# The gated layer of a four-layer graph network: transposes by DMA, one whole step at a time, scaled state

### What does this kernel compute?

```python
h = relu(layernorm(x))
for _ in range(3):
    a = adj @ h                                # used for both a_in and a_out
    av = concatenate([a, a], axis=-1)
    z = sigmoid(av @ w3.T + w3_b + h @ u3.T + u3_b)
    r = sigmoid(av @ w4.T + w4_b + h @ u3.T + u3_b)
    hv = tanh(av @ w5.T + w5_b + (r * h) @ u5.T + u5_b)
    h = (1 - z) * h + z * hv
x = x + h
```

### Which lines change?

The gated layer is written anew. One slot is one step of one stream, and slots of the two streams alternate. The tiles inside a step (neighbour sums, gates, candidate) exist once instead of once for each stream. TensorE's order in a slot is: the state's product, the neighbour sums, the gates from the sums, the candidate from the sums, the candidate from the reset state. The f16 parts of the new state are transposed by DMA from SyncE (four transposes of 128x512 a slot, in two slots of three of a stream), and the first state of a group is transposed the same way in the other direction. TensorE transposes only the last state of a group. Both sigmoids become tanh of half the argument, with the state kept doubled at each step (2^t times) and the scales folded into the activations, u5 and the last addition. The kept part is one VectorE instruction, and GpSimd forms the low part of the new state and the f32 first state.

```diff
+PLAIN_SCALE = {"u5": 0.5}
...
+            for out in (k.bias_z, k.bias_r):
+                step(dve.tensor_scalar(out[:], out[:], 0.5, None, ALU.mult))
...
+        def slots(pairs, first, last):
+
+            for n in range(SLOTS):
+                if n == 0:
+                    before = None if first else Slot(pairs - 1, SLOTS - 1)
+                else:
+                    before = Slot(pairs, n - 1)
+                ended = before is not None and before.t == STEPS - 1
+                turns = before is not None and not ended
+                renews = ended and not (last and n == SLOTS - 1)
+                yield before if turns else None, before if renews else None, before if ended else None, before, Slot(pairs, n)
...
+        @block.sync
+        def _(sp):
+            def turn_rows(st, pairs):
+
+                for part, ready in ((HI, st.rows_hi), (LO, st.rows_lo)):
+                    for c in range(CHUNKS):
+                        sp.wait_ge(ready, pairs * CHUNKS + c + 1)
+                        settle(sp, st)
+                        sp.dma_start_transpose(st.hT[:, part, c, :].rearrange("p (b n) -> p b n", b=GROUP),
+                                               st.rows[:, part, c].rearrange("p b f -> p (b f)")).then_inc(st.hT_in, 16)
+
+            def turn_state(s):
+
+                for part, ready in ((HI, h_hi), (LO, h_lo)):
+                    for c in range(CHUNKS):
+                        sp.wait_ge(ready, s.pairs * 2 * CHUNKS * (STEPS - 1) + (s.t * 2 + s.j) * CHUNKS + c + 1)
+                        settle(sp, s.st)
+                        sp.dma_start_transpose(s.st.rows[:, part, c],
+                                               s.st.hT[:, part, c, :]).then_inc(s.st.rows_in[c], 16)
...
             def body(pairs, first, last):
+                for turning, renewed, ended, before, s in slots(pairs, first, last):
+                    if before is not None:
+                        scale_new(before, 0)
+                        update(before, 0)
+                        scale_new(before, 1)
+                    a_low(s, 0)
+                    a_low(s, 1)
+                    if before is not None:
+                        update(before, 1)
+                    if renewed:
+                        rows_low(renewed.st, renewed.pairs + 1)
+                    reset(s)
+                    keep(s)
+                    if s.t == 1 and not last:
+                        norm(s.st, pairs + 1)
+                    if s.t == 2 and s.j == 0 and not last:
+                        norm_apply(streams[0], pairs + 1)
+                        norm_apply(streams[1], pairs + 1)
+                    if ended:
+                        finish(ended.st, ended.pairs)
...
+            def h_low(s):
+                for c in range(CHUNKS):
+                    pool.wait_ge(h_hi, s.pairs * 2 * CHUNKS * (STEPS - 1) + (s.t * 2 + s.j) * CHUNKS + c + 1)
+                    pool.tensor_tensor(s.st.hT[:, LO, c, :], s.st.h[(s.t + 1) % 2][:, c, :], s.st.hT[:, HI, c, :],
+                                       ALU.subtract).then_inc(h_lo, 1)
...
             def body(pairs, first, last):
+                for turning, renewed, ended, before, s in slots(pairs, first, last):
+                    a_high(s)
+                    if turning:
+                        h_high(turning)
+                    if renewed:
+                        rows_high(renewed.st, renewed.pairs + 1)
+                    gates(s)
+                    candidate(s)
...
             def body(pairs, first, last):
-                for t in range(STEPS):
-                    q = pairs * STEPS + t
-                    for st in streams:
-                        if t > 0 or not first:
-                            turn(st, q, st.h[t % 2 if t else STEPS % 2])
-                        gate_from_h(st, pairs, q)
-                        neighbours(st, pairs, t)
-                    for st in streams:
-                        gates_from_a(st, q)
-                        candidate(st, q)
-                        if t == STEPS - 1 and not last:
-                            start(st, pairs + 1)
+                for turning, renewed, ended, before, s in slots(pairs, first, last):
+                    if s.t == 0 and not first:
+                        pe.wait_ge(s.st.x_ready, pairs * CHUNKS)
+                    gate_from_h(s)
+                    neighbours(s)
+                    gates_from_a(s)
+                    if ended:
+                        turn(ended)
+                    candidate_from_a(s)
+                    candidate_from_h(s)
```

More of the change, by code:

```diff
@@ L1014, in __init__ @@
[L1014 to L1056, removed]
-        streams = [Stream(j) for j in range(2)]
+                self.j = j
+                self.settled = sem(f"gru_settled{j}")
+                self.stats = sb(f"stats{j}", [P, GROUP, 6])
+                self.moments = sb(f"moments{j}", [P, GROUP, 2])
@@ new lines, in __init__ @@
+                self.var_eps = sb(f"var_eps{j}", [P, GROUP])
+                self.rstd = sb(f"rstd{j}", [P, GROUP])
+                self.normed = sb(f"normed{j}", [P, GROUP, FEATURES])
+                self.h = [sb(f"h{n}_{j}", [P, CHUNKS, TOKENS]) for n in range(2)]
+                self.hT = sb(f"hT{j}", [P, 2, CHUNKS, TOKENS], F16)
+                self.rows = sb(f"rows{j}", [P, 2, CHUNKS, GROUP, P], F16)
+                self.moments_ready = sem(f"gru_moments_ready{j}")
+                self.rstd_step = sem(f"gru_rstd_step{j}")
@@ new lines, in __init__ @@
+                self.normed_ready = sem(f"gru_normed_ready{j}")
+                self.rows_hi = sem(f"gru_rows_hi{j}")
+                self.rows_lo = sem(f"gru_rows_lo{j}")
+                self.hT_in = sem(f"gru_hT_in{j}")
+                self.rows_in = [sem(f"gru_rows_in{j}_{c}") for c in range(CHUNKS)]
+                self.first_ready = sem(f"gru_first_ready{j}")
+                self.turned = sem(f"gru_turned{j}")
+                self.x_ready = sem(f"gru_x_ready{j}")
+        streams = [Stream(j) for j in range(2)]
@@ new lines, in gated_layer @@
+        aT = sb("aT", [P, 2, CHUNKS, TOKENS], F16)
+        r = sb("r", [P, CHUNKS, TOKENS])
+        rh = sb("rh", [P, 2, CHUNKS, TOKENS], F16)
+        z = sb("z", [P, CHUNKS, TOKENS])
+        kept = sb("kept", [P, CHUNKS, TOKENS])
+        new = sb("new", [P, CHUNKS, TOKENS])
+        a_ps = ps("a_ps", [P, CHUNKS, TOKENS])
+        gate_ps = ps("gate_ps", [P, CHUNKS, TOKENS])
+        mix_ps = ps("mix_ps", [P, CHUNKS, TOKENS])
+        a_ready = sem("gru_a_ready")
+        a_hi = sem("gru_a_hi")
@@ new lines, in gated_layer @@
+        a_lo = sem("gru_a_lo")
+        r_sum = sem("gru_r_sum")
+        r_ready = sem("gru_r_ready")
+        rh_full = sem("gru_rh_full")
+        rh_hi = sem("gru_rh_hi")
+        rh_lo = sem("gru_rh_lo")
+        z_sum = sem("gru_z_sum")
+        z_ready = sem("gru_z_ready")
+        kept_ready = sem("gru_kept_ready")
+        new_sum = sem("gru_new_sum")
+        new_ready = sem("gru_new_ready")
+        scaled = sem("gru_scaled")
+        h_ready = sem("gru_h_ready")
+        h_hi = sem("gru_h_hi")
@@ L1059, in gated_layer @@
+        h_lo = sem("gru_h_lo")
         block = ctx.enter_context(nc.Block())
+        PAIRS = GROUPS // 2
+        SLOTS = 2 * STEPS
         def nodes(b):
@@ L1071, in pipeline, with body @@
         def pipeline(eng, body):
             body(0, True, False)
-            with eng.Fori(1, GROUPS // 2 - 1) as pairs:
+            with eng.Fori(1, PAIRS - 1) as pairs:
                 body(pairs, False, False)
-            body(GROUPS // 2 - 1, False, True)
+            body(PAIRS - 1, False, True)
+        @block.sync
[14 more added lines that the diff above has]
+                                               s.st.hT[:, part, c, :]).then_inc(s.st.rows_in[c], 16)
+            def body(pairs, first, last):
+                for turning, renewed, ended, before, s in slots(pairs, first, last):
+                    if turning:
+                        turn_state(turning)
+                    if renewed:
+                        turn_rows(renewed.st, renewed.pairs + 1)
+            for st in streams:
+                turn_rows(st, 0)
+            pipeline(sp, body)
@@ L1098, in norm_apply, with rows_low @@
                                       ALU.mult).then_inc(st.normed_ready, 1)
-            def start(st, pairs):
-                q = pairs * STEPS
+            def rows_low(st, pairs):
                 for c in range(CHUNKS):
-                    dve.wait_ge(st.h_hi, q * 2 + c + 1)
-                    dve.scalar_tensor_tensor(st.hT[:, LO, c, :], st.gate_ps[:, c, :], 0.0, st.hT[:, HI, c, :],
-                                             ALU.max, ALU.subtract).then_inc(st.h_lo, 1)
-                for c in range(CHUNKS):
[L1108 to L1111, removed]
@@ L1113, in finish @@
-            def finish(st, j, pairs):
-                g = pairs * 2 + j
```

(234 more changed lines are left out.)

119 lines of the change are left out of this document (39 added, 80 removed).

### What did one profiled run look like?

How to read it: one execution, slowest core, us unless ns; L and a number is a source line. 1 busy time by engine, 2 the same in 40 slices (tenths; PEclk the granted TensorE clock), 3 DMA queues, 4 the chain that set the end, 5 groups by cost and what they waited for, 6 DMA issues and landing times. The chain is left out here.

```text
span 1569.9 us, 30540 instructions
## 1 busy us (share of the span) xinstructions
PE 1319.0 (84%) x10534; PEld 840.1 (54%) x10534; DVE 1177.2 (75%) x2260; ACT 960.9 (61%) x1740; POOL 844.6 (54%) x843
## 2 busy tenths in 40 slices
PE   0777773789889889689999999999999999999476
PEld 0555552567677677545544555445554455544365
DVE  6789882689989988766766767667766677656797
ACT  1677664688888888455555555555555555555475
POOL 3366555699999999433243432424324342243585
PEclk9999896899999999889999999999999999999799
DMA  4410000232232222000000000000000000000023
GB/s 139 135 54 0 0 1 20 68 76 68 60 73 69 60 72 69 13 1 1 1 1 1 0 0 0 0 0 0 0 0 0 0 0 0 0 1 0 14 94 108
DMA packets 52009, 47.11 MB, mean 30 GB/s; under 512 B 7024, under 2 KB 51824, under 8 KB 51952
## 3 DMA queue, kind: packets, MB, share of 16 engines
q1 hardware_dynamic: 51952, 46.37, 10.8%
HBM read 12.79 MB, written 8.39 MB: 13 GB/s over the span
## 5 line engine op out<-in xcount | busy, mean ns | idle before, releaser
L1207 POOL TENSOR_TENSOR gru_kept<-gru_z,gru_h 128x512 f32<-128x512 f32 x96 | 121.7, 1267 | 488.7 <-ACT gru_z L1256 488.7
L59 PE MATMUL gru_gate_ps<-gru_aT,w_split 128*128 128x512 f16 x1152 | 259.4, 379 | 21.9 <-ACT gru_r L1247 21.8
L59 PEld LDWEIGHTS gru_gate_ps<-gru_aT,w_split 128*128 128x128 f16 x1152 | 110.3, 98 | 154.9 <-ACT gru_r L1247 30.2
L1149 DVE TENSOR_TENSOR gru_new<-gru_new,gru_z 128x512 f32<-128x512 f32 x96 | 76.4, 801 | 119.8 <-ACT gru_new L1269 119.8
L1269 ACT ACTIVATE gru_new<-gru_mix_ps,bias_h 128x512 f32<-128x512 f32 x96 | 66.1, 689 | 155.9 <-PE gru_mix_ps L59 155.9
L792 POOL TENSOR_TENSOR att_score<-att_score,att_row_max 128x512 f32<-128x512 f32 x128 | 133.2, 1042 | 42.9 <-DVE att_row_max L738 42.9
L1209 POOL TENSOR_TENSOR gru_kept<-gru_h,gru_kept 128x512 f32<-128x512 f32 x96 | 142.7, 1486 | 7.5
L59 PE MATMUL gru_gate_ps<-gru_hT,w_split 128*128 128x512 f16 x576 | 132.9, 380 | 0.0
L59 PE MATMUL gru_mix_ps<-gru_aT,w_split 128*128 128x512 f16 x576 | 132.2, 379 | 0.0
L59 PE MATMUL gru_mix_ps<-gru_rh,w_split 128*128 128x512 f16 x576 | 132.2, 379 | 0.0
L1242 ACT CAST gru_aT<-gru_mix_ps 128x512 f16<-128x512 f32 x96 | 56.3, 586 | 110.0 <-PE gru_mix_ps L59 106.0
(11 more groups left out here) (164 smaller groups left out, 3261.1 us busy)
## 6 DMA issues: line engine op xcount, KB each, us to landing
att_stack_q<-att_qT SPq DMA_DIRECT2D x192, 64.0 KB, 2.0
att_stack_k<-att_kT SPq DMA_DIRECT2D x192, 64.0 KB, 2.0
x_res<-in_x SPq DMA_DIRECT2D x16, 512.0 KB, 3.5
out<-x_res SPq DMA_DIRECT2D x16, 512.0 KB, 2.9
raw_weights<-in_weights SPq DMA_DIRECT2D x1, 3328.0 KB, 15.3
rows<-in_rows SPq DMA_DIRECT2D x1, 512.0 KB, 4.0
raw_weights<-in_weights SPq DMA_DIRECT2D x1, 256.0 KB, 2.9
adj_raw<-in_adj SPq DMA_DIRECT2D x1, 128.0 KB, 4.0
```

The source lines that it names most:

```text
L59: last = pe.matmul(out, stationary(a, c), moving(b, c), start=start and c == 0 and n == 0, stop=stop and c == chunks - 1 and n == len(PART ...
L1149: dve.tensor_tensor(st.new[:, c, :], st.new[:, c, :], st.z[:, c, :], ALU.mult).then_inc(st.scaled, 1)
L1207: pool.tensor_tensor(st.kept[:, c, :], st.z[:, c, :], h[:, c, :], ALU.mult).then_inc(st.kept_step, 1)
```

### How fast was the old version?

| what | value |
|---|---|
| time, median of three | 1574.19 us |
| span of the profiled execution | 1569.9 us |
| TensorE matmul busy | 1319.0 us (84%) |
| VectorE busy | 1177.2 us (75%) |
| ScalarE busy | 960.9 us (61%) |
| GpSimd busy | 844.6 us (54%) |
| TensorE busy from 1000 to 1100 us, inside the gated layer | 95.95 us of 100 |
| VectorE, ScalarE, GpSimd busy in that stretch | 70.65, 53.87, 38.10 us |
| granted TensorE clock in that stretch | 1.00 |

### What happened to the run time?

About level: a run takes 0.38% more time than it did.

The changed kernel takes 1576.78 us, the median of 20 runs (1573.0 to 1582.29), against 1571.62 us of the kernel before in the same 20 rounds (1568.44 to 1577.45). The ratio is 1.0038, 95% interval [1.0027, 1.0049]: slower by 0.4%, a small but clear difference. Every compute engine is busy for less time, and the kernel is still slower. The granted TensorE clock is 1.00 from 700 to 1400 us in both kernels, so past the layer's start the clock plays no part.

What follows compares the result with a forecast made beforehand. TensorE was taken as the bound: 1.6 us a step removed, about 1.5 to 1.6 added, so 48 times about nothing, plus some 3 to 5 us at the layer's start, giving 1577 us, 8 times in 10 between 1562 and 1625.

Steps and rivals of the forecast that it cites:

- TensorE sets the pace: Gated layer: TensorE busy 96 us of 100, VectorE 71, so TensorE's time in each of one stream's 48 steps counts.
- Removed, 1.6 us a step: TensorE's steps: two of three state transposes save 0.6 us, normed-row transposes 0.3, waits before gates and neighbour sums 0.7.
- Added, 1.5 to 1.6 us a step: TensorE, every step: idle between neighbour sums and gates until the sums' low part is done, about 1.5 to 1.6 us.
- The other chains fit: Gated layer's steps: reset state ready before the candidate needs it; VectorE's order leaves about 1 us before the low part.
- The layer's start costs 3 to 5 us: Gated layer's start: first state comes through VectorE and DMA instead of TensorE alone, losing some 3 to 5 us.
- Four transposes by DMA fit in a slot: Each slot: DMA transposes begin about 5 us in, must land about 18 us after its start; overlapping at 4.0, four fit.
- The feared 1670 us: Slower case: four DMA transposes run one after another at 4 us each, landing 3 us late in 32 slots; about 1670 us.

### Why was the prediction right?

The main cause: in each of the gated layer's 48 steps of one stream the change took about 1.64 us of transposes and waits off TensorE and put 1.72 us of new waits on it, 1.57 of them between a step's neighbour sums and its gates. The forecast said that 48 steps would change by about nothing, that the layer's start would cost a little, and 1577 us; the kernel took 1576.78 us against 1571.62 us before, ratio 1.0038 [1.0027, 1.0049].

- *TensorE sets the pace, so its time in a step is what counts.* Right. With its transposes put back in 32 steps, read by nobody, the kernel took 29.1 us more; its layer grew by 27.8 us, which is 32 times 0.87.
- *Removed, 1.6 us a step: transposes of the state 0.6, of the normed rows 0.3, waits 0.7.* The steps show 0.58, 0.29 and 0.77.
- *Added, 1.5 to 1.6 us a step, because nothing fills TensorE between a step's neighbour sums and its gates.* Measured 1.57 us. (The forecast's own figures, 2.85 us from the start of the sums to the low part less 1.4, give 1.45; the sums are issued in 1.34 and the gates started 2.90 us after them.) That it is this order, and not some longer chain, is shown by exchanging the sums and the state's product alone: apart from 0.47 us in the layer's first step TensorE then never waits between its products, and the kernel took 1489.25 us, 87.5 us less. The product of 2.59 us covers a split of 1.57; placed ahead of the sums it covers nothing.
- *The other chains fit.* This is the step that was wrong in part. The two that the forecast names do fit: TensorE never waits for the reset state, and VectorE sat idle for 2.43 us before the low part of the sums. But VectorE's last addition of the new state, 0.69 us alone, ran into a GpSimd instruction and took 1.66; through ScalarE's cast it delayed the reset gate, and TensorE lost 0.22 us in 32 of 48 slots, 7 us in all. With only the GpSimd instruction held back, the kernel took 1570.89 us, 5.9 us less and level with the kernel before. So this missed term is as large as the whole measured slowdown of 5.2 us; without it the 48 steps would have come out about 3.4 us shorter than before (0.07 a step), not the same.
- *The layer's start costs 3 to 5 us.* Right, at the low end. The first product of the layer starts 15.45 us after the attention's last, not 12.79, because it waits for the first DMA transposes. It then takes 4.02 us instead of 3.31: after that idle time the granted clock was 0.60 from 676 to 682 us, in part the lower level of 1.2 GHz, against 0.89 in the kernel before, whose TensorE had transposed rows just ahead. That is 2.7 and 0.7 us. The layer's end gave back 1.4 us, which the forecast left out.
- *Four transposes by DMA fit in a slot.* Right, and with room. Each lands 2.4 us after issue, the bound used was 4.0. SyncE issued the four of one slot in 6.24 us, so the last had landed some 13 us after the slot's start, and the sums that read them started 18.7 us after it. With all 128 of the state left out the kernel took 1576.54 us, the same. The feared 1670 us assumed four transfers of 4 us one after another; four of 2.4 would fit even so. Advanced Engine Details and Errata of the Trainium skill, under X-Bar Transpose (TRN2), says that transpose DMAs are as fast as regular ones on this chip. The trace agrees as far as it can: a transpose of 128 KB took 2.4 us, the plain 128 KB load of the adjacency, which comes from HBM, 3.9, and the attention's plain 64 KB moves inside SBUF 2.0.

The forecast of the total is nearer than its terms deserve. In the two profiled executions the steps cost 3.4 us more and the start 3.4, while the forecast had nothing for the steps and 3 to 5 for the start; the missed 7 us were in part made up by 3.4 us of gains in the steps and 1.4 at the end, which it did not count on either; and its 1577 us started from a time before of 1574.19 us, a three-run median, where the 20-run median is 1571.62.

The stretched addition fits a rule of the skill. SBUF — State Buffer of the Trainium skill, under Who interferes with whom, says that a VectorE instruction with two SBUF inputs contends with a GpSimd instruction that reads SBUF, and that the one issued second blocks until the first is done. The trace agrees: VectorE's addition began 0.04 us after GpSimd's instruction of 1.16 us, ended 0.54 us after it, and returned to 0.68 us when GpSimd's was moved behind it. All 32 such additions of the changed kernel are stretched, and each ends 0.54 to 0.55 us after GpSimd's instruction.

### What carries over to other kernels?

When TensorE sets the pace, a change is worth the issue time that it takes off TensorE less the waits that it opens, and a new wait is predicted well from the rows of the chain behind it (here sums, cast, subtraction). A product that doesn't need the result of that chain belongs after the instruction that starts it, not before: the same two calls in the other order were worth 87.5 us here, where the 256 transposes of 32 slots put back cost 29.1. When work moves between VectorE and GpSimd, look at which of their instructions now run at the same time just ahead of a chain that TensorE waits for.

### What did the runs show of the hardware?

A DMA transpose of a 128x512 f16 tile between places in SBUF lands 2.4 us after issue (2.4 to 2.5), and SyncE is held 1.19 us by each. Four in a slot of 16 us changed neither TensorE's nor VectorE's durations: with them and without, the slot took 16.09 and 16.08 us, and VectorE's additions of the state 0.68 to 1.66 us each.

Where a VectorE instruction and a GpSimd instruction on 128x512 tiles, both with two inputs in SBUF, overlapped by more than 0.2 us in these runs, the one that began second took longer, whichever it was. In the changed kernel the first multiplication by the reset gate also began inside a GpSimd instruction: it took 1.16 us instead of 0.69 and ended 0.55 us after that one. Holding GpSimd back removed the collision with the addition and kept this one. There GpSimd's first instruction took 1.16 us, and its second began 0.16 us after a VectorE multiplication and took 1.60; the next multiplication, begun inside that, took 1.02. These stretched multiplications cost nothing: TensorE never waits for their results.
